# Attention and routed FFN in one block, scratch in W2's later homes, and a reordered tail

**Profiler page.** One profiled execution on the slowest core, in us unless ns is written; L12 is line 12 of the kernel. 1 busy time (PEld: TensorE's weight loads), 2 busy tenths in 40 slices (PEclk: granted clock), 3 DMA queues, 4 the chain that ended last, 5 costly groups with the idle time before them and its releaser, 6 DMA issues.

```text
span 516.4 us, 5348 instructions; the slowest of 8 cores (486.1 to 516.4 us)
## 1 busy us (share of the span) xinstructions
PE 381.1 (74%) x1768; PEld 262.2 (51%) x1768; DVE 404.8 (78%) x596; ACT 299.5 (58%) x417; POOL 187.6 (36%) x168
## 2 busy tenths in 40 slices
PE   0025873898998798899956434648995499999997
PEld 0025872745654544234544433637884388874442
DVE  4999998876769966666699899977688748999902
ACT  1149989994572661745666746474443619999500
POOL 7699921300004001001096969997751000000000
PEclk9999976788888678688866756789996788888888
DMA  6810002292010147111613202230200001110002
GB/s 152 304 39 1 2 3 75 76 302 76 0 42 0 42 125 242 51 41 30 164 42 112 73 12 82 82 83 8 76 0 0 7 35 41 42 42 20 0 1 81
DMA packets 10734, 33.62 MB, mean 65 GB/s; under 512 B 2833, under 2 KB 3537, under 8 KB 9170
## 3 DMA queue, kind: packets, MB, share of 16 engines
q1 hardware_dynamic: 10706, 33.28, 21.6%
HBM read 32.16 MB, written 1.11 MB: 64 GB/s over the span
## 4 chain that ended last, share of the span: by engine, by line
PE 33%; DVE 10%; issue 5%; POOL 4%; ACT 2%; DVEq 0%; POOLq 0%; ACTq 0%
PE PS L1890 17%; PE PS L1902 9%; DVE PS L1710 3%; PE PS L1870 3%; DVE sc_states L1710 3%; PE PS L653 2%; POOL sc_states L1520 2%; POOL sc_states L1513 2%; DVE lu_leaf L202 2%; DVE lu_w L202 1%; DVE sc_states L1718 1%; ACT PS L1579 1%; PE PS L1818 1%; PE PS L1846 0%; PE PS L1836 0%
## 5 line engine op out<-in xcount | busy, mean ns | idle before, releaser
L189 ACT ACTIVATE lu_leaf<-lu_word,lu_lut,lu_step 128x1024 f32<-128x1024 uint8 (+2 forms) x119 | 138.5, 1198 | 44.1 <-DVE lu_leaf L202 20.2
L202 DVE COPY_PREDICATED lu_leaf<-lu_word,lu_leaf 128x1024 f32<-128x1024 uint8 (+2 forms) x68 | 85.6, 1298 | 4.6 <-ACT lu_leaf L189 4.6
L1513 POOL TENSOR_TENSOR sc_states<-sc_du,sc_bs 128x1024 f32<-128x1024 f32 x31 | 76.5, 2493 | 14.3 <-DVE sc_states L1699 14.3
L1870 PE MATMUL PS<-ident,sc_states 128*128 128x128 f32 x256 | 47.5, 355 | 45.9 <-POOL sc_states L1520 37.1
L202 DVE COPY_PREDICATED lu_w<-lu_word,lu_leaf 128x1024 f32<-128x1024 uint8 (+2 forms) x51 | 66.8, 1312 | 3.1 <-ACT lu_w L189 1.5
L1870 PEld LDWEIGHTS PS<-ident,sc_states 128*128 128x128 f32 x256 | 41.2, 187 | 51.9 <-POOL sc_states L1520 40.1
L1579 ACT ACTIVATE PS<-sc_dt,sc_A 128x256 f32<-128x256 f32 x128 | 54.6, 466 | 17.6 <-DVE sc_states L1710 9.4
L1136 PE MATMUL PS<-home,lu_w 128*128 128x512 f32 x96 | 51.9, 707 | 1.4 <-ACT lu_w L858 1.4
L1890 PE MATMUL PS<-sc_xn,lu_w 128*128 128x256 f32 (+1 forms) x176 | 45.0, 414 | 10.0 <-DVE lu_w L202 6.8
L1710 DVE TENSOR_TENSOR_SCAN PS<-PS,sc_states 128x512 f32<-128x512 f32 x36 | 42.2, 1218 | 11.2 <-ACT PS L1579 11.0
L611 PE MATMUL PS<-s_QB,lu_w 128*32 128x64 f32 x256 | 19.7, 254 | 40.6 <-ACT s_QB L438 35.2
(11 more groups left out here) (235 smaller groups left out, 643.4 us busy)
## 6 DMA issues: line engine op xcount, KB each, us to landing
lu_word<-in_idx SPq DMA_DIRECT2D x15, 512.0 KB, 4.8
home<-in_W SPq DMA_DIRECT2D x6, 1024.0 KB, 11.6
home<-in_w_attn SPq DMA_DIRECT2D x4, 1024.0 KB, 13.1
sc_bs<-rows SPq DMA_DIRECT2D x8, 512.0 KB, 4.4
sc_cs<-rows SPq DMA_DIRECT2D x8, 512.0 KB, 4.9
w<-in_W SPq DMA_DIRECT2D x2, 1024.0 KB, 15.2
out_h<-h SPq DMA_DIRECT2D x4, 256.0 KB, 2.0
ff_b<-in_b SPq DMA_DIRECT2D x2, 256.0 KB, 3.7
```

Of the source, the lines that this page charges most:

```text
L189: eng.activation(out, self.bit(c, 0), ACT.Identity, bias=self.lut[:, 2 * j:2 * j + 1], scale=self.step16[:, j:j + 1]).then_inc(self.leaf_r, 1)
L202: eng.copy_predicated(part(to), self.bit(c, bit + 1), part(src)).then_inc(self.merged, 1)
L1513: eng.tensor_tensor(bu[:, m % RING], du[:, p], part_of(bs, m), ALU.mult).then_inc(bu_s, 1)
L1870: ins = eng.matmul(PS[:, YB + t, k * P:(k + 1) * P], bu[:, m % RING, k, t * P:(t + 1) * P], ident[:, :], start=False, stop=(n == SS - 1), ...
```

**Starting point.**

- measured, three runs: 518.7, 520.12, 520.19 us (median 520.12)
- the profiled execution's own time: 518.17 us
- its span, slowest core (all cores 486.1 to 516.4): 516.4 us
- TensorE products busy: 381.1 us (74%)
- VectorE busy: 404.8 us (78%)
- ScalarE busy: 299.5 us (58%)
- VectorE busy in the first batch row's scan, 258 to 323 us: 62.24 of 65 us
- TensorE products busy in the second's, 323 to 395 us: 51.49 of 72 us
- GpSimd busy: 187.6 us (36%)
- granted TensorE clock, mean of that core: 0.799
- chain that ended last, by engine: PE 33%, DVE 10%, issue 5%, POOL 4%, ACT 2%

**Computes.**

```python
h = _L0_tok_ref(x, log_dt, B_ri, inv_A_real, A_imag, 512)      # S4D kernel, 16 x 256 x 512
h = h + attention(_layernorm(h), wq, bq, wk, bk, wv, bv, wo, bo)   # linear attention: elu(Q)+1, elu(K)+1, 16 heads
h = h + routed_ffn(_layernorm(h), Wr, br, W1, b1, W2, b2)
h = h + selective_scan(_layernorm(h), W_dt_in, W_dt_out, b_dt_out, W_B, W_C, D, A_log)   # 16 states
h = h + lut_ffn(_layernorm(h), lut, gate_idx, up_idx, down_idx)

def routed_ffn(x, Wr, br, W1, b1, W2, b2):      # the 32 of 256 tokens with the largest logit
    weights, idx = top_k((x @ Wr + br)[..., 0], 32)
    fx = x at the sorted tokens
    out_l = gelu(fx @ W1 + b1) @ W2 + b2         # 512 -> 2048 -> 512
    return x.at[tokens].add(softmax(weights) * out_l)

def lut_ffn(x, lut, gate_idx, up_idx, down_idx):   # 512 -> 1376 -> 512, weights from a table of 16 values
    gate, up = x @ lut[gate_idx].T, x @ lut[up_idx].T
    return (silu(gate) * up) @ lut[down_idx].T
```

**Modification.** Attention and the routed FFN become one block. The scratch tiles of attention move from the lookup weights to `home` and `w2_upper`, so the quarters of W2 are fetched when the tile that lies in their place is no longer read; b1 and b2 move to the end of the lookup weights and are fetched first. `yn` and `raw` share the tile of `xn`, and `g` that of `va`. The tanh of a gate in the scan's steps comes one step later. Of the gates, 9 of the first row are done ahead, then 9 of the second row, and then the last two of both. The counts of lookup parts and of warming products change.

```diff
-POWERS_PARTS = (0, 0, 0, 4)
-SUMS_PARTS = 5
-A_PARTS = (13, 3, 1, 3, 1, 5, 2, 2, 5, 9)
-ROUTER_PARTS = (0, 3)
-F_PARTS = [3, 3, 6]
-SCAN_PARTS = (0, 0, 4, 0)
-N_PARTS = ([0, 1, 0, 1, 1, 0, 0, 0, 0, 1, 0, 1, 0, 0, 0, 0],
-           [0, 0, 0, 1, 0, 1, 0, 1, 0, 1, 0, 1, 0, 1, 0, 0])
-LAST_PARTS = 6
-GATE_PARTS = 4
-SCANNED, SHARED = 8, 10
-GATE_ORDER = [(0, k) for k in range(SHARED)] + [(1, k) for k in range(IB - 1)] + [(0, IB - 1), (1, IB - 1)]
-WARM = (0, 10, 2, 0, 6, 6)
+POWERS_PARTS = (0, 0, 2, 3)
+SUMS_PARTS = 4
+A_PARTS = (13, 2, 0, 5, 6, 3, 0, 2, 2, 10)
+ROUTER_PARTS = (1, 4)
+F_PARTS = [2, 1, 8]
+SCAN_PARTS = (1, 3, 2, 0)
+N_PARTS = ([0, 0, 0, 0, 0, 0, 0, 0, 0, 0, 1, 0, 0, 0, 1, 0],
+           [0, 0, 0, 0, 0, 2, 0, 1, 0, 0, 1, 0, 0, 0, 0, 2])
+LAST_PARTS = 9
+GATE_PARTS = 3
+SCANNED, SHARED = 8, 9
+GATE_ORDER = [(b, k) for b in range(NB) for k in range(SHARED)] + [(b, k) for k in range(SHARED, IB) for b in range(NB)]
+WARM = (1, 10, 2, 0, 4, 6)
...
# token_phase, in place of attention_phase and routed_ffn_phase
-        xT = lent(KB, SEQ)
-        qe = lent(KB, SEQ)
-        qr = lent(KB, SEQ)
-        q = lent(KB, SEQ)
-        kx = lent(T, DM)
-        kf = lent(T, DM)
+        xT = half_slot(upper, 0, KB)
+        qe = half_slot(home, 10, KB)
+        qr = half_slot(home, 11, KB)
+        q = half_slot(upper, 1, KB)
+        kx = half_slot(home, 8, T)
+        kf = half_slot(home, 9, T)
...
-        at = lent(T, DM)
-        aT = lent(KB, SEQ)
-        yn = lent(T, DM)
+        at = half_slot(upper, 2, T)
+        aT = half_slot(upper, 3, KB)
+        yn = xn
...
         @block.sync
-            lu.load(eng, START_LOADS)
-            for q in range(4):
-                eng.dma_start(w2[q], d["W2"][:, q * FB // 4:(q + 1) * FB // 4]).then_inc(C["w2_in"][q], 16)
-            for c in range(START_LOADS + 1, ATTN_LOADS):
-                lu.load(eng, c)
-            for j, used in ((WQ, p_q), (WK, p_k), (WV, p_v)):
-                eng.wait_ge(used, NB)
-                eng.dma_start(wa[:, j], d["W1"][:, j]).then_inc(C["w1_in"][j], 16)
-            eng.wait_ge(p_o, NB)
-            eng.dma_start(wa[:, WO], d["W1"][:, WO]).then_inc(C["w1_in"][WO], 16)
...
+            for j in range(4):
+                lu.load_to(eng, ("attention", j))
+            first(WK, p_k)
+            lu.load_to(eng, ("attention", 4))
+            first(WQ, p_q)
+            lu.load_to(eng, ("attention", 5))
+            second(1, q_r)
+            lu.load_to(eng, ("attention", 6))
+            first(WV, p_v)
+            lu.load_to(eng, ("attention", 7))
+            second(0, p_kv)
+            second(2, p_a, p_v)
+            lu.load_to(eng, ("attention", 8))
+            lu.load_to(eng, ("attention", 9))
+            first(WO, p_o)
+            second(3, p_o, t_a)
...
# scan_phase, ScalarE
-                    if back and GATE <= n < GATE + SCANNED:
-                        tanh(n - GATE)
+                    if back and GATE < n <= GATE + SCANNED:
+                        tanh(n - GATE - 1)
...
             tanh(SCANNED)
             transposed_f(NB - 1)
             lu.scalar_leaves(eng, "last")
-            tanh(SCANNED + 1)
...
# scan_phase, VectorE
             gated(SCANNED)
             lu.vector_parts(eng, "last")
-            gated(SCANNED + 1)
```

More of the change, by code:

```diff
@@ L97, in lookup_plan @@
     return by
-POWERS_PARTS = (0, 0, 0, 4)
-SUMS_PARTS = 5
-A_PARTS = (13, 3, 1, 3, 1, 5, 2, 2, 5, 9)
-ROUTER_PARTS = (0, 3)
-F_PARTS = [3, 3, 6]
-SCAN_PARTS = (0, 0, 4, 0)
-N_PARTS = ([0, 1, 0, 1, 1, 0, 0, 0, 0, 1, 0, 1, 0, 0, 0, 0],
-           [0, 0, 0, 1, 0, 1, 0, 1, 0, 1, 0, 1, 0, 1, 0, 0])
-LAST_PARTS = 6
-GATE_PARTS = 4
-SCANNED, SHARED = 8, 10
-GATE_ORDER = [(0, k) for k in range(SHARED)] + [(1, k) for k in range(IB - 1)] + [(0, IB - 1), (1, IB - 1)]
-WARM = (0, 10, 2, 0, 6, 6)
+POWERS_PARTS = (0, 0, 2, 3)
[11 more added lines that the diff above has]
+WARM = (1, 10, 2, 0, 4, 6)
 PARTS_BY = lookup_plan()
-START_LOADS = min(PARTS_BY["sums"] // 9 + 3, len(LCH))
-ATTN_LOADS = min(PARTS_BY["routed"] // 9 + 3, len(LCH))
-FFN_LOADS = min(PARTS_BY[("ffn", len(F_PARTS) - 1)] // 9 + 3, len(LCH))
 def rows_of(k):
@@ L141, in __init__ @@
         self.parts = 0
+        self.loaded = 0
         self.leaves_made = 0
@@ L164, in load, with load_to @@
         eng.dma_start(self.word[:, c % WORDS, 0:n], self.d["idx"][:, at:at + n]).then_inc(self.index_in[c % WORDS], 16)
+    def load_to(self, eng, place):
+        while self.loaded < min(PARTS_BY[place] // 9 + WORDS, len(LCH)):
+            self.load(eng, self.loaded)
+            self.loaded += 1
     def spread(self, eng, c):
@@ L350, in _ @@
             eng.dma_start(lu.lut[:, :], d["lut"].unsqueeze(0).broadcast_to([P, NLUT])).then_inc(lu.table_in, 16)
-            lu.load(eng, 0)
-            lu.load(eng, 1)
-            lu.load(eng, 2)
+            lu.load_to(eng, "start")
             eng.dma_start(C["bq"][:, :], d["bq"]).then_inc(C["bias_in"], 16)
@@ L359, in _ @@
                 eng.dma_start(wa[:, j], d["w_attn"][j]).then_inc(C["wa_in"][j], 16)
-            for c in range(3, START_LOADS):
-                lu.load(eng, c)
+            lu.load_to(eng, "sums")
             eng.wait_ge(by_token, NB)
@@ L469, in _ @@
             evacuate(NCH - 1)
-            lu.more_leaves(eng, 3)
+            lu.more_leaves(eng, 2)
             for c in range(NB):
@@ L474, in _ @@
                 if c == 0:
-                    lu.more_leaves(eng, 2)
+                    lu.more_leaves(eng, 1)
         @block.vector
@@ L682, in normalised, with token_phase @@
             ins.then_inc(done, 1)
-def attention_phase(nc, PS, d, C, h, lu, wa, fx, w2, pt, ol):
+def token_phase(nc, PS, d, C, h, lu, wa, fx, w2, w2_upper, pt, ol):
     assert NB == 2
@@ L693, in attention_phase, with half_slot @@
         ident, halves = C["ident"], C["halves"]
[L695 to L699, removed]
+        home, upper = C["home"], w2_upper[:, :, :].rearrange("p f n -> p (f n)")
+        def half_slot(tile, at, n):
+            return tile[:, at * T * DM:(at + 1) * T * DM].rearrange("p (n m) -> p n m", n=n)
         bq, bk, bv, bo, wr, br = (C[name] for name in ("bq", "bk", "bv", "bo", "Wr", "br"))
@@ L731, in attention_phase @@
         oh, ow = (ol[:, (j + 1) * T * TOPK:(j + 2) * T * TOPK].rearrange("p (t k) -> p t k", t=T) for j in range(2))
-        assert free[0] >= LW * (PARTS_BY["routed"] // 9 + 1) and PARTS_BY["routed"] % 9 < LEAF_FREE[5]
+        b1, b2 = (lu.w[:, at * DM:(at + n) * DM] for at, n in ((WCOLS // DM - PAIRS - 1, PAIRS), (WCOLS // DM - 1, 1)))
+        b1 = b1.rearrange("p (j n) -> p j n", j=PAIRS)
+        raw = xn
+        g = va[:, :, :, :].rearrange("p t k v -> p (t k v)")[:, 0:PAIRS * DM].rearrange("p (j k n) -> p j k n", j=PAIRS, k=KB)
+        assert NT * 2 == P and FB == 2 * PAIRS * KB and PAIRS == T
+        assert PARTS_BY[("ffn", len(F_PARTS) - 1)] // 9 < len(LCH) - 3
         bias_in, const_s = C["bias_in"], sem("const_s")
@@ L745, in attention_phase @@
             sem(n) for n in ("ex_r", "es_r", "p_x", "p_g", "w_s", "ow_r", "fx_r", "p_t", "pt_r"))
+        c_in, b2_zero = sem("c_in"), sem("b2_zero")
+        w1_in, w2_in = C["w1_in"], C["w2_in"]
+        p_1, raw_r, t_r, g_r, p_2, o_r = sem("p_1"), sem("raw_r"), sem("t_r"), sem("g_r"), sem("p_2"), sem("o_r")
+        FIRST, TURNED = 4, 6
         WQ, WK, WV, WO = range(4)
@@ L758, in _, with fetch @@
         def _(eng):
-            lu.load(eng, START_LOADS)
-            for q in range(4):
-                eng.dma_start(w2[q], d["W2"][:, q * FB // 4:(q + 1) * FB // 4]).then_inc(C["w2_in"][q], 16)
-            for c in range(START_LOADS + 1, ATTN_LOADS):
-                lu.load(eng, c)
-            for j, used in ((WQ, p_q), (WK, p_k), (WV, p_v)):
-                eng.wait_ge(used, NB)
-                eng.dma_start(wa[:, j], d["W1"][:, j]).then_inc(C["w1_in"][j], 16)
-            eng.wait_ge(p_o, NB)
-            eng.dma_start(wa[:, WO], d["W1"][:, WO]).then_inc(C["w1_in"][WO], 16)
+            def fetch(j, home_of, source, arrived, *free):
+                for used in free:
+                    eng.wait_ge(used, NB)
+                eng.dma_start(home_of[:, j] if home_of is wa else home_of[j], source).then_inc(arrived[j], 16)
+            first = lambda j, *free: fetch(j, wa, d["W1"][:, j], w1_in, *free)
+            second = lambda j, *free: fetch(j, w2, d["W2"][:, j * FB // 4:(j + 1) * FB // 4], w2_in, *free)
+            for half in range(2):
+                rows = slice(half * NT, (half + 1) * NT)
+                eng.dma_start(b1[rows], d["b1"][half].unsqueeze(0).broadcast_to([NT, PAIRS, DM])).then_inc(c_in, 16)
+            eng.dma_start(b2[0:NT, :], d["b2"].unsqueeze(0).broadcast_to([NT, DM])).then_inc(c_in, 16)
+            for j in range(4):
[14 more added lines that the diff above has]
+            second(3, p_o, t_a)
+            lu.load_to(eng, "routed")
+            for f in range(len(F_PARTS)):
+                lu.load_to(eng, ("ffn", f))
```

(43 more changed lines are left out.)

**Effect.** Change in run time: -10.7%.

| | before | after |
|---|---|---|
| median (runs) | 519.94 us (10) | 465.29 us (9) |
| ratio, 95% interval | | 0.8929 (0.8901 to 0.8957) |
| profiled span, slowest core | 516.4 us | 463.5 us |
| spans of all cores | 486.1 to 516.4 us | 461.0 to 463.5 us |
| granted clock by core | 0.796 to 0.856 | 0.847 to 0.859 |

A forecast was written before the change was run, and what follows sets the result against it. In each stage another engine ends last, so each part was priced in its own stage: 3 + 2 + 3 + 3 + 5.5 = 16.5 us, less about 3.5 for clock and lookups, giving 507 us, range 499 to 516.

The forecast's parts named there:

- The sum's baseline: Whole kernel: the time the gains are taken from, 520 us, taken as the schedule's own time.
- its term for the clock: Whole kernel: about 3.5 us taken off the gain for a lower clock in denser stretches and lookups landing badly in attention.
- The lookups placed anew: Attention: lookup parts that land badly there, a loss within the about 3.5 us taken off together with the clock.
- The block's end, 3 us: Between attention and routed FFN: TensorE idles 3.08 us until every engine leaves the block; merging gives about 3 us.
- fetching the weights later: Attention: taking weights later costs little, as six of eight quarters are asked for before the second output product.
- The warming products, 2 us: Entering the scan: twelve warming products end over 4 us after the waiting input is there; eight give 2 us.
- The first row's scan, 2 to 4 us: First row's scan: VectorE is busy 62.24 of 65 us; three lookup parts fewer give 2 to 4 us.
- The tanh's loop, 3 us: Second row's scan: ScalarE's tanh waits for the gate product, delaying decays and VectorE's scan; one step later gives 3 us.
- The tail, 5.7 us: Tail: TensorE idles for chunk 9's merge; second row's gates first start at 405.85, not 411.58, giving 5.7 us.
- The strongest way to the other side: Tail's clock sinks to about 0.75, costing 8 us; attention is held up by 12; ends at 524. Chance of slower 0.08.

**Why the prediction was wrong.**

The direction was right and the size was not: 507 us with a range of 499 to 516 was forecast, and 465.3 measured, 55 us under the kernel before. **The main cause is a schedule shorter by 29 us** (486.1 to 457.4 us between two cores that both ran their dense stretches at a granted clock near 1.00, the 2.4 GHz level; the second is from a repetition of the changed kernel on another chip). **The other 24 us are the clock of the kernel before in that comparison**: its slowest core stood at about 0.81 in most of its dense stretches, the tail included, and ended at 516.4 us, 30.3 us after a core of the same execution at the upper level, while the changed kernel's slowest core lost only 463.5 - 457.4 = 6.1 us in that way. 30.3 + 28.7 - 6.1 = 52.9 us is the difference of the two profiled spans.

**The sum's baseline and its term for the clock: failed.** The prediction took 520 us as the schedule's own time, though the first profile showed cores of the same program at 486.1 and at 516.4 us, and then took 3.5 us off the gain for a clock that would sink in the denser stretches. The clock did the opposite in the first comparison. That it is not simply a gift of the change is shown by the kernel before on three other occasions: 490.2, 500.7 and 500.7 us, against which the whole change gave a ratio of 0.944 in one and 0.933 (0.930 to 0.936) in another, not 0.893. Whether the change helps the clock on a chip where the kernel before runs at 520 us stays open: no such case came back. In the first comparison the low clock did not fall on both kernels alike: the kernel before took 506 to 524 us in ten executions, the changed one 463.7 to 466.2 in nine of ten, so a share of the change in those 24 us is not ruled out.

**Attention was left out of the sum: failed.** The lookups placed anew were booked as a small loss there. In fact attention up to its last output product fell from 91.7 to 84.5 us on the cores at the upper level, while the stage before it grew by 1.9 us (1.2 of which the core with only tail and tanh changed shows as well); the counts alone do it (82.5 us), the merge alone does not (92.1). Nearly all of it lies behind the router's logits, and two things make it up. The second batch row's output waits for VectorE; before, four merges of about 1.3 us each stood in front of the work that releases it, and TensorE was idle for 2.93 us; with two of them it is idle for 0.28. And behind that wait the kernel before had a granted clock of 0.50, the 1.2 GHz level, for 7 us. Kernel before, core 4, timeline, with its row by stretch (PE, PEld, DVE, ACT, POOL, clock, DMA) at the end:

```profile
160.96 1.35 DVE L202 COPY_PREDICATED lu_leaf<-lu_word,lu_leaf 128x1024 f32<-128x1024 uint8 x1
...
162.21 1.29 DVE L202 COPY_PREDICATED lu_w<-lu_word,lu_leaf 128x1024 f32<-128x1024 uint8 x1
...
163.40 1.34 DVE L202 COPY_PREDICATED lu_leaf<-lu_word,lu_leaf 128x1024 f32<-128x1024 uint8 x1
...
164.84 1.30 DVE L202 COPY_PREDICATED lu_w<-lu_word,lu_leaf 128x1024 f32<-128x1024 uint8 x1
168.18 1.97 PE L1086 MATMUL PS<-ident,lu_w 128*128 128x128 f32 x8 [2.93 <-DVE lu_w L1022]
...
171.75 9.56 PE L1136 MATMUL PS<-home,lu_w 128*128 128x512 f32 x16 [0.61 <-ACT lu_w L858]
...
168.20:175.30 7.10, 6.49 (x20) 3.61 (x21) 7.03 (x9) 7.05 (x9) 0.00 (x0) 0.50 0.12 48
```

Changed kernel, core 0, where the router's logits had come at the same time (155.69 against 155.67 us):

```profile
161.67 1.34 DVE L204 COPY_PREDICATED lu_leaf<-lu_word,lu_leaf 128x1024 f32<-128x1024 uint8 x1
...
165.04 1.66 PE L1135 MATMUL PS<-ident,w 128*128 128x128 f32 x8 [0.28 <-DVE w L1058]
```

The repetition of the changed kernel, core 0, the same output product and stretch, at 1.00:

```profile
168.97 7.13 PE L1185 MATMUL PS<-home,w 128*128 128x512 f32 x16 [1.15 <-ACT w L886]
...
166.10:173.20 7.10, 5.89 (x26) 3.23 (x27) 7.03 (x11) 6.79 (x8) 0.00 (x0) 1.00 0.57 170
```

From the logits to the end of the output product the kernel before takes 25.5 us, the repetition 19.2. Of these 6.3 us, 3.1 lie ahead of the transposes that had waited, 2.6 of them the shorter wait. The other 3.2 lie behind it, where the products ran at the lower level before: the transposes take 3.0 against 1.7 us, the sixteen products of the output 9.56 against 7.13, while the wait for ScalarE between them was 0.5 us shorter before. All cores of the kernel before take 25.4 us or more here, all of the kernel with only the new counts 19.4 to 21.7. That the wait brought the clock down is how the rows follow each other; no run tested it by itself.

**The block's end, 3 us: the mechanism and the size were right, taken alone.** The stage from the last output product to the FFN went from 17.8 to 15.2 us with the merge alone, the whole kernel by 3.4 us in the medians (by the ratio, 0.990, 4.8 us). Beside the new counts the stage gains more: unmerged, they lengthen it to 20.8 us, as more parts stand at the block's end, and the whole change has 15.1. For the whole kernel with counts and tail changed, the merge gave 9.0 us between medians, but 3.3 on the four cores at the higher clock. That fetching the weights later costs nothing was not tried by itself. The whole change takes 84.5 us in attention where the counts alone take 82.5, but on a core whose clock dipped to 0.89 there; cores of the changed kernel that had 1.00 reach the logits after 63.3 to 64.2 us, cores with the new counts and no merge after 62.6 to 64.1.

**The warming products, 2 us: right.** With eight instead of twelve the transposes that stand behind them come 6.9 instead of 8.7 us after the FFN's scatter, and the stage into the scan fell from 27.0 to 25.4 us, 1.6. They were not changed alone, and the counts alone bring this stage to 26.2.

**The first row's scan, 2 to 4 us: right in kind, too small.** It fell from 87.6 to 80.9 us, 6.7, and does so with the counts alone. VectorE is the limit there, and only three parts went; at about 1.3 us each these are 3.9 us; what the other 3 us are was not taken apart.

**The tanh's loop, 3 us: right in kind, too small.** The second row's scan fell from 56.3 to 49.8 us, 6.5. With the tanh alone put back the kernel took 5.6 us more (6.3 on the cores at the higher clock), and VectorE's waits for the decays came back (7.6 us against none in this stage). The prediction kept the term at 3 us because TensorE looked full. By the waits TensorE was part of the loop itself: ScalarE waited for it 26.9 us in this stage with the tanh back and 13.6 us with the tanh late.

**The tail, 5.7 us: right.** With the second row's gates first, the gates' stage went from 55.2 to 49.9 us, 5.3, with TensorE busy for 47.71 of 48 us, and VectorE kept up. The strongest way to the other side, attention held up by 12 us and the tail at a sinking clock, did not happen: attention gained, and the tail ran at 0.93 to 1.00.

These terms, each read between cores at the upper level, come to 2.7 + 1.6 + 6.7 + 6.5 + 5.3 = 22.8 us where 16.5 were forecast before the deduction; attention and the FFN, less the 1.9 us lost before them, add 7.1 + 0.8 - 1.9 = 6.0. That is the 28.8 us of the stages.

**What to carry to other kernels.**

Before summing terms, compare the cores of the profile with each other: if cores that run the same program lie 30 us apart and their identical products take 592 and 698 ns, then the slowest core's span is no baseline for a schedule, and a gain measured against it mixes two things. Small chores that fill idle time (here table merges of 1.3 us) are worth nothing on average and a lot in the wrong place: look for the ones that stand in front of an instruction that another engine waits for, and look at TensorE's clock behind such a wait, as here the slower products behind it cost about as much (3.2 us) as the wait itself (2.6 us). An engine that is full in the middle of a loop may be full only because its own consumer feeds the loop back; taking the wait out of the loop gave 6.5 us where its busy share had made the prediction count 3.

**What the runs showed of the hardware.**

The granted clock stood at values besides those of its two levels, and one of them, 0.81, held for whole stages: products of 128 x 512 took 698 ns at it and 592 ns at 1.00. It went by groups of cores: in the first profile of the kernel before, cores 0 to 3 had 0.81 in the tail, cores 4 and 5 had 1.00, cores 6 and 7 changed to 1.00 at about 420 us; and between 120 and 150 us cores 0, 1, 6 and 7 had 0.81 and cores 2 to 5 had 1.00. The Trainium skill, "TensorE: Matmul & The Clock Gate", in the section "Seeing it yourself", tells of a peak-current limiter that takes a whole die to 13/16 of the full clock once a third core of that die runs dense matmuls. The value agrees with the 0.81. That it takes whole dies does not hold here: two cores of a die had 0.81 and the other two 1.00 in the stretch just named. Nor does dense work on three cores always bring it on: in the first profile of the changed kernel all eight cores ran the down products side by side, and core 0's took 592 ns.

The level was not the same from chip to chip. One unchanged kernel had medians of 490.2, 500.7 and 500.7 us on three chips and 519.9 us in the first comparison, and its cores' mean clocks lay near 0.855 in the 490 us group and at 0.796 to 0.856 in the profile of the 520 us one.
